# Decoder layer on one core: heads innermost in the q/k projection, wide score rows in three 64-row terms

## The chip, the cores and the metric

The kernel runs on one core of one Trainium2 chip. The metric is the device time of one execution in microseconds; lower is better. Before the change three runs took 2687.8, 2689.57 and 2690.87 us, so the median is 2689.57 us. Times inside the profile are microseconds from the first instruction of one profiled execution.

## The reference, cut to what matters

Four sequences of 1024 tokens and 1024 features go through three residual blocks, each followed by a layer norm: self-attention, cross-attention to a context, and a feed-forward product quantised to fp8. Only the first is touched:

```
q = (x @ Wq).reshape(b, t, 16, 64);  k, v = the same with 4 heads
q, k = rope(q), rope(k)          # first and second 32 features of a head are rotated as pairs
att = softmax(causal(q k^T / 8)) # 4 query heads share one key head
y = att v;  x = layernorm(x + y @ Wo)
```

All is float32. The kernel keeps that precision by splitting each operand into a high part, rounded to the type fp32r in which the matmuls run, and a low part, the rest. A product is then high x high + low x high + high x low; the term low x low may be there or not.

## The kernel before, in words

The stages follow each other, each an own block of instruction streams for TensorE (PE), VectorE (DVE), ScalarE (ACT), GpSimd (POOL) and the sync engine (SP), which issues every DMA. A block ends for all engines together.

**Projection** (`project_qkv`, lines 176 to 520). Eight blocks of 512 tokens (n), each with six pairs of output tiles: values, keys, and four of queries. A pair is two tiles of 128 columns by 512 tokens; for keys and queries the first tile holds the first 32 features of four heads, the second the other 32. Per pair TensorE runs 8 chunks of contraction, each with 3 terms by 2 tiles, 48 matmuls of 512 columns (line 360). x of the next block is transposed by TensorE in eight chunks of four (line 337), placed in between: one in each of pairs 1 to 4, three in pair 5, one in pair 0 of its own block; each chunk is split by ACT (line 401, high) and DVE (line 453, low), and at most two chunks wait to be split. After a pair DVE makes four products with the cosine and sine tables (line 469), POOL adds them up in twos (lines 513, 514), ACT writes the high part into the one buffer `split` (line 412) and DVE the low part (line 480). ACT waits before its write until the previous pair's stores have landed (lines 404, 405). In ACT's order that split stands before the split of the x chunk of the same pair.

SP stores the four quarters of `split` with one DMA each to `qT_all` or `kT_all` (line 294). The 128 partitions are 4 heads by 32 features, and the destination is walked in that order:

```python
dst = heads.rearrange("(x s e f) t -> s e x f t", s=2, e=2, f=HALF)[s, e, first:first + GROUP, :, cols]
```

so its outermost size is 4 heads, then 32 features, then 512 tokens (2 KB). In HBM a head is 128 rows: 64 high, 64 low. Values go out another way (line 286). SP's order is by pair: in pair 1 the eight loads of x of the next block (line 265), each half waiting for the transposes that free its place, then in each pair the stores of the pair before. In pair 5 of block 6 SP also loads keys and four tiles of queries for attention (lines 322 to 324).

**Attention** (`attention`, lines 573 to 824). Sixteen groups (sequence by key head); a group has eight units, tiles of 128 queries taken in the order `TILES = (7, 0, 6, 1, 5, 2, 4, 3)`; tile t sees t + 1 key tiles, so a row of scores is (t + 1) x 128 keys wide. Each unit has four rows, one for each query head. The order of the instructions is a written string for each engine (line 533): S scores, T transposes, V product with values, M maximum, E exponential, H and L high and low split, N scaling.

A row of scores (lines 711 to 715) uses a query tile whose 128 partitions hold 64 high and 64 low rows, against keys of which the high half stands in both partition halves (part 0), and the low half likewise (part 1): two matmuls of 128 contraction rows give all four terms. The code cuts a row at its bank of 512 columns, so tiles 4 to 7 need two banks and four matmuls; a second piece of 128 is widened to 256 columns. A small matmul adds the causal mask (line 714). There are two score buffers of two banks; DVE's maximum (line 781) and ACT's exponential (line 755) read a row.

A query tile is one DMA (line 126), four tiles form a ring, and the load of a unit is issued when the scores of the unit four before are done.

Of the kernel before, what the change touches and what calls it, by code (L numbers as in the profile page):

```python
# [85 lines left out]
class Staging:  # L86
# [2 lines left out]


    PAIRS = 2 + HKV
    Q_TILES = 4
    OUTPUT_CHUNKS = 5
    CONTEXT_TILES = 4

    def __init__(self, nc, ctx):
        sem = lambda name: ctx.enter_context(nc.semaphore(name))

        def overlay(*tensors):

# [4 lines left out]
        self.kT, self.qT = overlay(("kT0", [P, 2, T], F32R), ("qT", [P, self.Q_TILES, GROUP, P], F32R))  # L105
# [9 lines left out]
        self.k_loaded = sem("k_loaded")  # L115
        self.q_loaded = [sem(f"q_loaded{i}") for i in range(self.Q_TILES)]
        self.wo_loaded = [sem(f"wo_loaded{i}") for i in range(self.OUTPUT_CHUNKS)]
        self.y_loaded = sem("first_y_loaded")
        self.cross_w_loaded = sem("xw_loaded")
        self.bias_loaded = sem("xbias_loaded")  # L120
        self.context_loaded = [sem(f"c_loaded{i}") for i in range(self.CONTEXT_TILES)]

    def load_q(self, sp, qT, group, t, v):
        r = v % self.Q_TILES
        rows = slice(group * GROUP * P, (group + 1) * GROUP * P)
        sp.dma_start(self.qT[:, r].bitcast(F32), qT[rows, t * P:(t + 1) * P].rearrange("(h p) t -> p h t", p=P))\
            .then_inc(self.q_loaded[r], 16)

    def load_k(self, sp, kT, group, to=None):
        to = self.kT if to is None else to  # L130
        for half in range(2):
            sp.dma_start(to[half * DH:(half + 1) * DH].bitcast(F32),
                         kT[group * P:(group + 1) * P, :].rearrange("(s d) t -> d s t", d=DH)).then_inc(self.k_loaded, 16)

    def load_wo(self, sp, wo, k):

# [37 lines left out]


def project_qkv(nc, K, staging, semaphores, x, w_qkv, rope_cos, rope_sin, qT_out, kT_out, v_out):

    with ExitStack() as ctx:  # L180
# [78 lines left out]
        def _(sp):  # L259
# [14 lines left out]
            def store(q, s):  # L274
# [15 lines left out]
                sp.wait_ge(ready, q + 1)  # L290
                heads, first = (kT_out, b * HKV) if pair == KEYS else (qT_out, b * H + (pair - QUERIES) * GROUP)
                for e in range(2):
                    dst = heads.rearrange("(x s e f) t -> s e x f t", s=2, e=2, f=HALF)[s, e, first:first + GROUP, :, cols]
                    sp.dma_start(dst, split[:, e, s, :].bitcast(F32)).then_inc(stored, 16)

            load_x(0, 0)
# [9 lines left out]
            for n in range(NB):  # L306
                for pair in range(PAIRS):
                    q = n * PAIRS + pair
                    if n == 0 and 3 <= pair + 3 < PAIRS:
                        load_w(pair + 3, 0)  # L310
                        load_w(pair + 3, 1)
                    if pair == 1 and n + 1 < NB:
                        load_x(n + 1, 0)
                        load_x(n + 1, 1)
                    if q > 0:
# [2 lines left out]
                    if n == NB - 2 and pair == PAIRS - 1:  # L318
                        for stored in (hi_stored, lo_stored):
                            sp.wait_ge(stored, 2 * PAIRS * 32)  # L320
                        sp.wait_ge(w_lo_ready, 2 * PAIRS)
                        staging.load_k(sp, kT_out, 0)
                        for v in range(staging.Q_TILES):
                            staging.load_q(sp, qT_out, 0, AttentionPlan.TILES[v], v)
            store(PQ - 1, 0)
            store(PQ - 1, 1)
# [246 lines left out]
def attention(nc, K, staging, finished, stores, semaphores, qT_in, kT_in, v_in, wo, yT):  # L573
    with ExitStack() as ctx:
# [46 lines left out]
        def width(n):  # L621
            return (plan.unit(n // GROUP)[1] + 1) * P

        def probabilities(of, n):
            v, h = n // GROUP, n % GROUP
            tt = plan.unit(v)[1]
            slot = (plan.end(v) - tt) % JOBS
            return of[:, slot:slot + tt + 1, h, :]
# [4 lines left out]
        def _(sp):  # L633
# [28 lines left out]
            def load_next():  # L662
# [4 lines left out]
                for k in range(staging.OUTPUT_CHUNKS):  # L667
                    staging.load_wo(sp, wo, k)

            load_k(1)  # L670
            load_v(0)
            load_v(1)
# [23 lines left out]
        def _(pe):  # L696
            def scores(n):
                v, h = n // GROUP, n % GROUP
                group, tt = plan.unit(v)
                if h == 0:  # L700
                    pe.wait_ge(q_loaded[v % Q_RING], (v // Q_RING + 1) * 16)
                    if v % UNITS == 0:
                        pe.wait_ge(k_loaded, (group + 1) * 32)
                after(pe, exp_done, n - S_RING + 1)
                out = ps_s[n % S_RING]
                banks = 1 + tt // CHUNK
                for m in range(banks):
                    first = m * BANK
                    wide = max(min(width(n) - first, BANK), 2 * P)
                    for part in range(2):  # L710
                        nc.tensor.matmul(out[:, first:first + wide], qT[:, v % Q_RING, h, :],  # L711
                                         kT[group % 2][:, part, first:first + wide],
                                         start=(part == 0), stop=(part == 1 and m < banks - 1))
                nc.tensor.matmul(out[:, width(n) - P:width(n)], K.ident_h[:], K.mask[:], start=False, stop=True)\  # L714
                    .then_inc(s_done, 1)

# [32 lines left out]
        def _(act):  # L749
            def exponential(n):  # L750
                v = n // GROUP
                act.wait_ge(max_ready, n + 1)
                if n % GROUP == 0:
                    after(act, p_transposed, plan.end(v) - JOBS + 1)
                nc.scalar.activation(probabilities(prob, n), ps_s[n % S_RING][:, 0:width(n)].rearrange("p (j k) -> p j k", k=P),  # L755
                                     ACT.Exp, bias=neg_max[:, n % ROWS:n % ROWS + 1], accum_out=row_sum[:, n % ROWS:n % ROWS + 1])\
                    .then_inc(exp_done, 1)

# [19 lines left out]
        def _(dve):  # L778
            def maximum(n):
                dve.wait_ge(s_done, n + 1)  # L780
                nc.vector.tensor_reduce(neg_max[:, n % ROWS:n % ROWS + 1], ps_s[n % S_RING][:, 0:width(n)], axis=AX.X, op=ALU.max,  # L781
                                        negate=True).then_inc(max_ready, 1)

            def reciprocal(m):
# [1157 lines left out]


# [13 lines left out]
```

## Time and profile before

| | |
|---|---|
| profiled execution, its own time | 2688.87 us |
| its span | 2687.1 us |
| median of three runs | 2689.57 us |
| mean granted TensorE clock | 0.946 of full speed |
| busy: PE, PE weight loads, DVE, ACT, POOL | 2436.7, 1945.0, 1620.3, 1187.2, 883.1 us |
| projection, by TensorE's instructions | about 10 to 723 us |
| attention, by TensorE's instructions | 757 to about 1600 us |

Busy time is the union of an engine's instructions; DMA issues do not count. TensorE's matmuls overlap: the distance from one start to the next is what one costs, and the recorded length of one is longer. A row of a timeline can merge several instructions (x2, x4); the time in square brackets is the idle time before it and what ended it. "PEq" is TensorE's sequencer: the engine came out of the end of a block.

### The profile page before, as it was taken

The page shows a single profiled execution, that of the slowest core. Times are in us where ns is not written, and L with a number is a line of the kernel's source. Part 1 is how long each engine was busy: PE and PEld are TensorE (multiplying, and loading weights), DVE is VectorE, ACT ScalarE, POOL GpSimd, SP SyncE. Part 2 cuts the span into 40 slices and gives each one's busy share as a digit, 9 for nine tenths or more (in the row PEclk, how much of TensorE's full clock was granted, in tenths as well). Part 3 has the DMA queues.
Part 4 walks back from the last instruction along what each step waited for, and adds up shares of the span by engine and source line. Part 5 has one row for each costly group of instructions (what it writes and reads, how often), then busy time and mean ns, then how long its engine had stood idle before and what let it go on. Part 6 is the DMA issues. An engine that isn't in the chain of part 4 may idle for free. (4 is left out here: it accounts for less than half of the span.)

```text
span 2687.1 us, 35293 instructions
## 1 busy us (share of the span) xinstructions
PE 2436.7 (91%) x13050; PEld 1945.0 (72%) x13065; DVE 1620.3 (60%) x2673; ACT 1187.2 (44%) x2287; POOL 883.1 (33%) x930
## 2 busy tenths in 40 slices
PE   7788778878769999999999979999989999999797
PEld 6576566757658887887888867888867878888543
DVE  4332222223268989888888877644445555565698
ACT  2111111011059999999999972100133222221298
POOL 0111111111136666666666642111110101010297
PEclk9899898889979999999999989999988999999899
DMA  6223322333234444444444445443321222212265
GB/s 203 94 75 98 99 92 77 102 101 94 79 102 118 116 103 120 112 110 111 118 114 107 105 116 194 174 164 127 124 86 63 75 83 75 83 63 79 105 224 205
DMA packets 234378, 301.67 MB, mean 112 GB/s; under 512 B 13536, under 2 KB 154848, under 8 KB 234208
## 3 DMA queue, kind: packets, MB, share of 16 engines
q1 hardware_dynamic: 234208, 299.42, 35.4%
q8 instruction: 104, 1.70, 0.3%
q14 instruction: 66, 0.54, 0.1%
HBM read 165.15 MB, written 117.44 MB: 105 GB/s over the span
## 5 line engine op out<-in xcount | busy, mean ns | idle before, releaser
L808 POOL TENSOR_SCALAR prob<-prob,factor 128x640 f32<-128x640 f32 (+7 forms) x512 | 376.1, 747 | 297.7 <-DVE factor L787 297.6
L781 DVE TENSOR_REDUCE neg_max<-ps_s 128x1 f32<-128x640 f32 (+7 forms) x512 | 386.3, 754 | 92.6 <-PE ps_s L714 86.2
L711 PE MATMUL ps_s<-kT,qT 128*128 128x512 f32 (+2 forms) x1536 | 384.0, 361 | 38.2 <-PEq L180 33.8
L755 ACT ACTIVATE prob<-ps_s,neg_max 128x640 f32<-128x640 f32 (+7 forms) x512 | 382.1, 747 | 54.1 <-DVE neg_max L781 47.9
L791 DVE TENSOR_TENSOR pT_lo<-ps_t,pT_hi 128x512 fp32r<-128x512 f32 x576 | 382.4, 680 | 4.3 <-ACT pT_hi L762 3.4
L762 ACT ACTIVATE pT_hi<-ps_t 128x512 fp32r<-128x512 f32 x576 | 337.1, 601 | 14.3 <-PE ps_t L723 10.6
L711 PEld LDWEIGHTS ps_s<-kT,qT 128*128 128x128 f32 x1536 | 270.1, 190 | 98.3 <-issue 44.8
L723 PE MATMUL ps_t<-ident_r,prob_words 128*128 128x128 f32 x2304 | 270.8, 248 | 1.1 <-DVE pT_lo L791 0.2
L513 POOL TENSOR_TENSOR product<-product 128x512 f32<-128x512 f32 x40 | 51.5, 1289 | 640.9 <-DVE product L469 640.9
L736 PE MATMUL ps_o<-pT_hi,v_sb 128*128 128x512 f32 x576 | 259.4, 450 | 1.2 <-ACT y_both L767 0.9
L360 PE MATMUL ps_w<-xT_hi,w_qkv_hi 128*128 128x512 f32 x768 | 255.8, 416 | 0.7 <-DVE w_qkv_lo L448 0.7
L412 ACT ACTIVATE split<-product 128x1024 fp32r<-128x1024 f32 x40 | 42.5, 1062 | 482.4 <-DMA qT_all<-split 285.1
L360 PE MATMUL ps_w<-xT_hi,w_qkv_lo 128*128 128x512 f32 x768 | 247.4, 404 | 0.0
L723 PEld LDWEIGHTS ps_t<-ident_r,prob_words 128*128 128x128 f32 x2304 | 231.1, 141 | 21.0 <-issue 2.5
L360 PE MATMUL ps_w<-xT_lo,w_qkv_hi 128*128 128x512 f32 x768 | 245.0, 401 | 0.0
L736 PE MATMUL ps_o<-pT_lo,v_sb 128*128 128x512 f32 x576 | 227.0, 394 | 0.0
L453 DVE TENSOR_TENSOR xT_lo<-ps_x,xT_hi 128x512 fp32r<-128x512 f32 x64 | 43.4, 689 | 284.7 <-ACT xT_hi L401 284.2
L360 PEld LDWEIGHTS ps_w<-xT_hi,w_qkv_lo 128*128 128x128 f32 x768 | 151.8, 198 | 33.8
L360 PEld LDWEIGHTS ps_w<-xT_lo,w_qkv_hi 128*128 128x128 f32 x768 | 150.3, 196 | 33.2
L814 POOL TENSOR_TENSOR y_sb<-y_both,y_low 64x512 f32<-64x512 f32 x128 | 164.6, 1286 | 24.6 <-DMA y_low<-y_both 24.5
L996 PE MATMUL ps_out<-wo_hi,y_hi 128*128 128x512 f32 x512 | 159.4, 393 | 12.9 <-DVE y_lo L1079 12.8
L360 PEld LDWEIGHTS ps_w<-xT_hi,w_qkv_hi 128*128 128x128 f32 x768 | 145.9, 198 | 26.8 <-issue 0.9
(167 smaller groups left out, 4142.2 us busy)
## 6 DMA issues: line engine op xcount, KB each, us to landing
qT_all<-split SPq DMA_DIRECT2D x128, 256.0 KB
qT<-qT_all SPq DMA_DIRECT2D x128, 256.0 KB, 3.1
x_in<-x SPq DMA_DIRECT2D x64, 512.0 KB, 3.3
x_in<-in_x SPq DMA_DIRECT2D x64, 256.0 KB, 5.3
kT<-kT_all SPq DMA_DIRECT2D x32, 512.0 KB, 7.0
y_low<-y_both SPq DMA_DIRECT2D x128, 128.0 KB, 2.2
yT<-y_sb SPq DMA_DIRECT2D x128, 128.0 KB, 2.9
x_res<-in_x SPq DMA_DIRECT2D x32, 512.0 KB, 3.5
```

The source lines that it names most:

```text
L360: last = nc.tensor.matmul(ps_w[q % 2][:, c * BANK:(c + 1) * BANK], w[:, pair, k, c, :], xs[:, slot(n, k), :], start=(k == 0 and s == 0), s ...
L513: nc.gpsimd.tensor_tensor(product[:, 0, :], product[:, 0, :], product[:, 1, :], ALU.subtract)
L711: nc.tensor.matmul(out[:, first:first + wide], qT[:, v % Q_RING, h, :], kT[group % 2][:, part, first:first + wide], start=(part == 0), sto ...
L723: last = nc.tensor.transpose(ps_t[k % T_RING][:, h * P:(h + 1) * P].bitcast(F32R), prob_words[:, k % JOBS, h, :], K.ident_r[:])
L736: last = nc.tensor.matmul(ps_o[:], v_sb[:, group % 2, j].rearrange("p e d -> p (e d)"), pT[:, k % PT, :], start=(j == 0 and part == 0), st ...
L755: nc.scalar.activation(probabilities(prob, n), ps_s[n % S_RING][:, 0:width(n)].rearrange("p (j k) -> p j k", k=P), ACT.Exp, bias=neg_max[: ...
L762: nc.scalar.activation(pT_hi[:, k % PT, :], ps_t[k % T_RING][:], ACT.Copy).then_inc(pT_hi_ready, 1)
L781: nc.vector.tensor_reduce(neg_max[:, n % ROWS:n % ROWS + 1], ps_s[n % S_RING][:, 0:width(n)], axis=AX.X, op=ALU.max, negate=True).then_inc ...
L791: nc.vector.tensor_tensor(pT_lo[:, k % PT, :], ps_t[k % T_RING][:], pT_hi[:, k % PT, :].bitcast(F32), ALU.subtract)\
L808: nc.gpsimd.tensor_scalar(row, row, factor[:, n % ROWS:n % ROWS + 1], 1.0, ALU.mult, ALU.mult).then_inc(p_normed, 1)
L814: nc.gpsimd.tensor_tensor(y_sb[:, r, :], y_both[0:DH, r, :], y_low[:, r, :], ALU.add).then_inc(y_ready, 1)
L996: last = nc.tensor.matmul(ps[t % 2][:, cols], y[:, t % 2, k, :], w[:, k, cols], start=(k == 0 and s == 0), stop=(k == KD - 1 and s == 2))
```

## The change

1. The columns of the q and k weights, the rotary tables and the store go by feature, then head, where they went by head, then feature. Partition p of a tile is head p mod 4, feature p div 4. The destination of a store is walked as 32 features, 4 heads, 512 tokens.
2. SP issues the loads of x of the next block in pair 0, where it did so in pair 1.
3. Score rows of 512 keys or more (tiles 3 to 7) are computed as three terms of 64 contraction rows: high x high, low x high, high x low. The row is cut in the middle; the left half uses partitions 0 to 63 of queries and keys, the right half partitions 64 to 127. The row is placed so that the cut falls on the border of its two banks. Narrower rows keep two matmuls of 128 contraction rows.
4. A query tile for that has two slots of 128 columns for each head: for wide rows high and low stand in both partition halves; for narrow rows the first slot alone is used, as before. A tile is loaded by two DMAs; the ring has three tiles, of which two are loaded before the projection ends and the third at the start of attention. Keys get two semaphores in place of one.

```diff
-    Q_TILES = 4
+    Q_TILES, Q_EARLY = 3, 2
...
     def load_q(self, sp, qT, group, t, v):
         r = v % self.Q_TILES
-        rows = slice(group * GROUP * P, (group + 1) * GROUP * P)
-        sp.dma_start(self.qT[:, r].bitcast(F32), qT[rows, t * P:(t + 1) * P].rearrange("(h p) t -> p h t", p=P))\
-            .then_inc(self.q_loaded[r], 16)
+        heads = qT[group * GROUP * P:(group + 1) * GROUP * P, t * P:(t + 1) * P]
+        for half in range(2):
+            to = self.qT[half * DH:(half + 1) * DH, r].bitcast(F32)
+            if t < CHUNK - 1:
+                sp.dma_start(to[:, :, 0, :], heads.rearrange("(h s d) t -> s d h t", s=2, d=DH)[half]).then_inc(self.q_loaded[r], 16)
+            else:
+                sp.dma_start(to.rearrange("d h s t -> d (h s) t"), heads.rearrange("(x d) t -> d x t", d=DH))\
+                    .then_inc(self.q_loaded[r], 16)
...
-                    dst = heads.rearrange("(x s e f) t -> s e x f t", s=2, e=2, f=HALF)[s, e, first:first + GROUP, :, cols]
+                    dst = heads.rearrange("(x s e f) t -> s e f x t", s=2, e=2, f=HALF)[s, e, :, first:first + GROUP, cols]
...
-                    if pair == 1 and n + 1 < NB:
+                    if pair == 0 and n + 1 < NB:
                         load_x(n + 1, 0)
                         load_x(n + 1, 1)
...
-                        for v in range(staging.Q_TILES):
+                        for v in range(staging.Q_EARLY):
...
+        def row_of_scores(n):
+
+            first = BANK - width(n) // 2 if width(n) >= BANK else 0
+            return ps_s[n % S_RING][:, first:first + width(n)]
...
+            for v in range(staging.Q_EARLY, Q_RING):
+                load_q(v)
             load_k(1)
...
-                out = ps_s[n % S_RING]
-                banks = 1 + tt // CHUNK
-                for m in range(banks):
-                    first = m * BANK
-                    wide = max(min(width(n) - first, BANK), 2 * P)
+                out = row_of_scores(n)
+                q = qT[:, v % Q_RING, h]
+                if tt < CHUNK - 1:
                     for part in range(2):
-                        nc.tensor.matmul(out[:, first:first + wide], qT[:, v % Q_RING, h, :],
-                                         kT[group % 2][:, part, first:first + wide],
-                                         start=(part == 0), stop=(part == 1 and m < banks - 1))
+                        nc.tensor.matmul(ps_s[n % S_RING][:, 0:max(width(n), 2 * P)], q[:, 0, :], kT[group % 2][:, part, 0:max(width(n), 2 * P)],
+                                         start=(part == 0), stop=False)
+                else:
+                    for term, (q_part, k_part) in enumerate(((0, 0), (1, 0), (0, 1))):
+                        for half in range(2):
+                            rows = slice(half * DH, (half + 1) * DH)
+                            cols = slice(half * width(n) // 2, (half + 1) * width(n) // 2)
+                            nc.tensor.matmul(out[:, cols], q[rows, q_part, :], kT[group % 2][rows, k_part, cols],
+                                             start=(term == 0), stop=(term == 2 and half == 0))
...
-    angle = np.tile(angle, (P // HALF, 1))
+    angle = np.repeat(angle, P // HALF, axis=0)
...
-    halves = lambda w: w.reshape(D, -1, GROUP, 2, HALF).transpose(1, 0, 3, 2, 4).reshape(-1, D, 2 * P)
+    halves = lambda w: w.reshape(D, -1, GROUP, 2, HALF).transpose(1, 0, 3, 4, 2).reshape(-1, D, 2 * P)
```

The maximum and the exponential read `row_of_scores(n)` in place of the first columns of the buffer.

## Rows read from the trace of the kernel before

**Rows 1.** Two stretches: us; busy us (instructions) per engine; clock, DMA share, GB/s.

```profile
400.00:500.00 100.00, 75.86 (x334) 62.02 (x335) 25.98 (x38) 12.30 (x18) 12.69 (x10) 0.87 0.31 102
1200.00:1300.00 100.00, 99.79 (x671) 80.69 (x671) 89.63 (x165) 91.84 (x213) 67.05 (x80) 1.00 0.44 114
```

**Rows 2.** Waits over the whole span (us in total, times, longest).

```profile
ACT split L412 <- DMA qT_all<-split: 285.1, 24, 14.3
...
PE ps_x L337 <- DMA x_in<-in_x: 74.2, 8, 10.4
...
PE ps_x L337 <- DVE xT_lo L453: 56.4, 8, 8.6
...
PE ps_s L711 <- PEq L180: 33.8, 1, 33.8
```

**Rows 3.** Timeline of ScalarE in the third block (start, length, what, idle before).

```profile
251.59 1.06 ACT L412 ACTIVATE split<-product 128x1024 fp32r<-128x1024 f32 x1 [13.48 <-DMA kT_all<-split]
...
266.63 1.07 ACT L412 ACTIVATE split<-product 128x1024 fp32r<-128x1024 f32 x1 [13.49 <-DMA qT_all<-split]
```

**Rows 4.** Two stretches of 2 us: a v store, then a q store.

```profile
229.00:231.00 2.00, 2.00 (x11) 1.65 (x10) 0.00 (x0) 0.00 (x0) 0.00 (x0) 1.00 0.99 265
260.00:262.00 2.00, 2.00 (x10) 1.66 (x9) 0.00 (x0) 0.00 (x0) 0.20 (x1) 1.00 0.26 102
```

**Rows 5.** Timeline of SP's queue: the x load of a block.

```profile
209.12 7.30 SPq L265 DMA_DIRECT2D x_in<-in_x  x8
```

**Rows 6.** Timeline of TensorE in the projection: first, third and last block.

```profile
32.19 0.80 PE L346 MATMUL ps_v<-ident_r,vT_words 128*128 128x128 f32 x8
...
247.86 0.45 PE L337 MATMUL ps_x<-ident_r,x_words 128*128 128x128 f32 x4
...
259.14 0.46 PE L337 MATMUL ps_x<-ident_r,x_words 128*128 128x128 f32 x4
...
722.12 0.62 PE L360 MATMUL ps_w<-xT_hi,w_qkv_lo 128*128 128x512 f32 x2
722.57 0.61 PE L360 MATMUL ps_w<-xT_lo,w_qkv_hi 128*128 128x512 f32 x2
```

**Rows 7.** Timeline at the handover to attention: ScalarE, VectorE, TensorE.

```profile
751.99 1.06 ACT L412 ACTIVATE split<-product 128x1024 fp32r<-128x1024 f32 x1 [14.01 <-DMA qT_all<-split]
...
753.07 1.23 DVE L480 TENSOR_TENSOR split<-product,split 128x1024 fp32r<-128x1024 f32 x1 [11.25 <-ACT split L412]
...
757.02 2.04 PE L711 MATMUL ps_s<-kT,qT 128*128 128x512 f32 x4 [33.83 <-PEq L180]
```

**Rows 8.** Groups by line (count; busy us, mean ns of one; idle before).

```profile
L469 DVE TENSOR_TENSOR product<-ps_w,cos_sb 128x512 f32<-128x512 f32 x80 | 54.8, 686 | 52.0 <-PE ps_w L360 50.2
L513 POOL TENSOR_TENSOR product<-product 128x512 f32<-128x512 f32 x40 | 51.5, 1289 | 640.9 <-DVE product L469 640.9
```

**Rows 9.** Timeline of TensorE in attention, within one group.

```profile
1225.04 0.81 PE L723 MATMUL ps_t<-ident_r,prob_words 128*128 128x128 f32 x8
1225.69 0.46 PE L736 MATMUL ps_o<-pT_hi,v_sb 128*128 128x512 f32 x1
1225.99 0.39 PE L736 MATMUL ps_o<-pT_lo,v_sb 128*128 128x512 f32 x1
1226.22 1.09 PE L711 MATMUL ps_s<-kT,qT 128*128 128x512 f32 x4
...
1230.32 0.40 PE L711 MATMUL ps_s<-kT,qT 128*128 128x256 f32 x2
1230.56 0.23 PE L714 MATMUL ps_s<-mask,ident_h 128*128 128x128 bf16 x1
```

**Rows 10.** Groups by line and form, TensorE, 830 to 1480 us.

```profile
L736 PE MATMUL ps_o<-pT_lo,v_sb 128*128 128x512 f32 x455 | 179.3, 394 | 0.0
L714 PE MATMUL ps_s<-mask,ident_h 128*128 128x128 bf16 x404 | 92.7, 229 | 0.0
```

**Rows 11.** The q loads of line 126.

```profile
DMA to landing us min/median/max: 2.7/3.1/12.8
```

More of the change, by code:

```diff
@@ L104, in __init__ @@
         self.weights, self.product = overlay(("w_qkv_in", [P, 2, KD, 2 * P], F32), ("product", [P, 4, BANK], F32))
-        self.kT, self.qT = overlay(("kT0", [P, 2, T], F32R), ("qT", [P, self.Q_TILES, GROUP, P], F32R))
+        self.kT, self.qT = overlay(("kT0", [P, 2, T], F32R), ("qT", [P, self.Q_TILES, GROUP, 2, P], F32R))
         self.wo, self.y = overlay(("wo_in", [P, self.OUTPUT_CHUNKS, D], F32), ("first_y", [P, KD, P], F32))
@@ L113, in __init__ @@
         self.bias = ctx.enter_context(nc.sbuf_tensor("xbias", [P, 2], F32))
-        self.k_loaded = sem("k_loaded")
+        self.k_loaded = [sem(f"k_loaded{i}") for i in range(2)]
         self.q_loaded = [sem(f"q_loaded{i}") for i in range(self.Q_TILES)]
@@ L132, in load_k @@
             sp.dma_start(to[half * DH:(half + 1) * DH].bitcast(F32),
-                         kT[group * P:(group + 1) * P, :].rearrange("(s d) t -> d s t", d=DH)).then_inc(self.k_loaded, 16)
+                         kT[group * P:(group + 1) * P, :].rearrange("(s d) t -> d s t", d=DH)).then_inc(self.k_loaded[group % 2], 16)
     def load_wo(self, sp, wo, k):
@@ L700, in scores @@
                 if h == 0:
-                    pe.wait_ge(q_loaded[v % Q_RING], (v // Q_RING + 1) * 16)
+                    pe.wait_ge(q_loaded[v % Q_RING], (v // Q_RING + 1) * 32)
                     if v % UNITS == 0:
-                        pe.wait_ge(k_loaded, (group + 1) * 32)
+                        pe.wait_ge(k_loaded[group % 2], (group // 2 + 1) * 32)
                 after(pe, exp_done, n - S_RING + 1)
-                out = ps_s[n % S_RING]
-                banks = 1 + tt // CHUNK
-                for m in range(banks):
-                    first = m * BANK
-                    wide = max(min(width(n) - first, BANK), 2 * P)
-                    for part in range(2):
-                        nc.tensor.matmul(out[:, first:first + wide], qT[:, v % Q_RING, h, :],
-                                         kT[group % 2][:, part, first:first + wide],
-                                         start=(part == 0), stop=(part == 1 and m < banks - 1))
+                out = row_of_scores(n)
+                q = qT[:, v % Q_RING, h]
+                if tt < CHUNK - 1:
+                    for part in range(2):
+                        nc.tensor.matmul(ps_s[n % S_RING][:, 0:max(width(n), 2 * P)], q[:, 0, :], kT[group % 2][:, part, 0:max(width(n), 2 * P)],
[7 more added lines that the diff above has]
+                                             start=(term == 0), stop=(term == 2 and half == 0))
                 nc.tensor.matmul(out[:, width(n) - P:width(n)], K.ident_h[:], K.mask[:], start=False, stop=True)\
@@ L754, in exponential @@
                     after(act, p_transposed, plan.end(v) - JOBS + 1)
-                nc.scalar.activation(probabilities(prob, n), ps_s[n % S_RING][:, 0:width(n)].rearrange("p (j k) -> p j k", k=P),
+                nc.scalar.activation(probabilities(prob, n), row_of_scores(n).rearrange("p (j k) -> p j k", k=P),
                                      ACT.Exp, bias=neg_max[:, n % ROWS:n % ROWS + 1], accum_out=row_sum[:, n % ROWS:n % ROWS + 1])\
@@ L780, in maximum @@
                 dve.wait_ge(s_done, n + 1)
-                nc.vector.tensor_reduce(neg_max[:, n % ROWS:n % ROWS + 1], ps_s[n % S_RING][:, 0:width(n)], axis=AX.X, op=ALU.max,
+                nc.vector.tensor_reduce(neg_max[:, n % ROWS:n % ROWS + 1], row_of_scores(n), axis=AX.X, op=ALU.max,
                                         negate=True).then_inc(max_ready, 1)
```

## The prediction

> **What bounds the kernel now.** I read the profile in four steps: busy time by stretch, then who waited for whom, then the timelines of the stretches that stood out, then what the DMA engines moved there. The two stretches that the change touches are unlike. In the projection (0 to 723 us) TensorE is busy only three quarters of the time and its mean granted clock is 0.87; in attention (757 to about 1600 us) it is busy 99.8% at clock 1.00, with ScalarE at 91.8% and VectorE at 89.6% close behind [rows 1].
>
> The list of waits says what TensorE lacks. It sits idle 74.2 us before transposes of x, for the DMA of x, 56.4 us before such transposes for xT_lo, and once 33.8 us between projection and attention; ScalarE waits 285.1 us for q stores [rows 2]. These are one chain. ScalarE's split of a pair goes into the only `split` buffer, so it waits until the previous pair's stores have landed: two splits stand 15.0 us apart, 13.5 of them waiting for the DMA [rows 3]. TensorE needs only 11.3 us for a pair [rows 6]. So the stores run behind TensorE over pairs 1 to 5, ScalarE comes late to the splits of x queued behind, and TensorE stops. SP is held in the same stores and issues the next x load at 209.12 [rows 5], so x is late too. At the end TensorE is through two pairs ahead of the stores, which makes the 33.8 us.
>
> Why the stores are slow: while they run the DMA engines are 0.26 busy at 102 GB/s; the store of v moves as many bytes at 0.99 busy and 265 GB/s [rows 4]. 0.26 is four engines of 16, and four is the outermost size of the store's destination (heads, then rotary frequencies). That reading is an inference; no other store here has four outermost.
>
> **Stores and x load, part by part.** The new order makes the outermost size 32 and leaves bytes and 2 KB pieces as they are. Bounds: nothing gained (15.0 us a pair), or v's pace. I take v's pace, the nearest row: 1 MB at 265 GB/s is 4.0 us. The Trainium skill (DMA: Bandwidth & Descriptors, "Why a DMA increments its semaphore by 16 and not by 1") gives a DMA the largest number of engines up to 16 that divides the outermost sizes of both sides; 4 before fits the 0.26 of the trace, and by it the new store would get 16, which no run shows yet.
>
> What would be late next? After a pair's last matmul come four products of 0.69 and two rotations of 1.29 [rows 8], the split of 1.06 and its low part of 1.23 [rows 7]: 7.6 us, then 4.0 of stores and about 2 to land, 13.6 in all. The next pair's split needs the buffer 11.3 + 2.7 + 2.6 = 16.6 us after the same point. So 3 us are spare; the new store could run at 7 us and TensorE would still set the pace.
>
> The x load moves from pair 1 to pair 0, ahead of the last q store of the block before. Its eight DMAs cost 7.3 us of SP's queue [rows 5]; the first four can go before the block begins, the rest when the eighth chunk is transposed (about 1.4 us in), so SP is free at about 5 us and that store is ready only at 6.5. Nothing new waits. In the first block the load also passes two weight loads that are needed 30 us later. x is wanted 15 us into the block; issued from 3 us ahead of it, 2 MB at v's pace of 265 GB/s take 7.9 us: landed by about 11, so the DMA wait goes.
>
> The projection without stalls: a pair with one chunk of transposes takes 11.28 us; of it eight steps of three 0.45 us pairs of matmuls are 8 x 1.36 = 10.89, so the chunk is 0.39 [rows 6]. A block is 48 x 1.36 + 8 x 0.39 + 0.7 for v = 69.1 us. From v's transposes of block 0 (32.19) to the end (723.2) it took 691.0 us; seven blocks and the last 38 steps without chunks take 483.7 + 52.4 = 536. That is 155 us saved: 120 of idle time (the two waits less the 10 at the start) and 35 of matmuls at a lowered clock after each stop.
>
> The handover: from the start of the last split to attention's first matmul it is 5.0 us [rows 7], before it 2.7 of products and 2.6 of rotations: 10.5 instead of 33.8, saving 23. Projection and handover together: 178 us.
>
> The order of columns, the rope table and the weights are only relabelled: same instructions, same shapes, cost nothing.
>
> **Score rows.** Per group of 32 rows, 12 keep their two matmuls. The 20 rows of 512 to 1024 keys had 2 or 4 matmuls on 128 contraction rows and get 6 on 64, each with its weight load, each half as wide as the row. Before, streaming at 0.23 us per 512 columns and 0.12 per 256 [rows 9], 384 in proportion, rows of 512 to 1024 take 0.46, 0.70, 0.70, 0.82 and 0.93: 3.61 (640 is padded to 768). There are 64 of each width in the kernel. No row of this trace has a 64-row matmul, so I bound three things.
>
> If the halves run beside each other, a term takes the larger of half the width and of two weight loads. Load pace: transposes, 128 columns each, go at 0.081 us a piece; 256-column matmuls at 0.12 [rows 9]. At 0.081 the five widths sum to 2.8, saving 0.8 x 64 = 52 us. At 0.12 all five are 0.72, 3.6: nothing saved. I take the middle, 0.10: terms of 0.20, 0.20, 0.20, 0.205 and 0.23 sum to 3.1, saving 33 us.
>
> If the halves run one after the other, 6 x (0.12 + 0.146 + 0.176 + 0.205 + 0.23) = 5.25, costing 1.64 x 64 = 105 us.
>
> Each of the 320 wide rows enters and leaves the 64-row form, 640 switches. Between nothing and 0.24 us each: the 0.16 by which a matmul's recorded 394 ns exceeds its 0.23 pace [rows 10], plus the 0.07 that a first 512-column matmul takes longer after a transpose (0.30 against 0.23, rows 9). The nearest row is that 0.07; about half of the wide rows pay it on entry already, so I take 160 entries and 320 exits, 35 us. So attention nets 0, between -52 and +260.
>
> The Trainium skill (TensorEngine Tiling (Array Packing), "Tiling Modes", Key Properties) says that changing the tiling mode, not only the tile, drains TensorE; that speaks for the upper end of the switch, 640 x 0.24 = 154 us, and by it attention would be 121 us longer. No row here shows a switch.
>
> A quicker TensorE cannot be used to the full: ScalarE is 91.8% busy, so at most 8% of 840 us is open, and the orders of the four engines are fixed. A slower TensorE counts in full.
>
> q tiles are fetched one unit later (ring of three) and twice as large for wide rows. In 650 us 404 rows, 101 units, pass, 6.4 us each [rows 10]; a load issued three units ahead has about 12.9 us, and landing took 3.1 [rows 11], twice that with two DMAs. Eight more issues a group are 4 us of SP's queue per 51. Hidden; if not, a few us at the start.
>
> **Sum.** The profiled execution took 2688.87 us (span 2687.1), 0.7 below the median, so no correction. 2688.9 - 155 - 23 + 0 = 2511 us. Later stages are untouched.
>
> **The rivals.**
> A, the forecast: 2511, with its own range 2475 to 2550.
> B, loads at 0.081 and free switches: -45 after what ScalarE lets through, 2466. For it: the transposes' pace. Against it: six loads a row.
> C, each switch empties the array: +60 to +125, 2571 to 2636. For it: a matmul's record outlasts its pace by 0.16. Against it: full-width forms of different length follow each other without such a gap.
> D, the change does not do what it says: the halves run one after the other, and each switch costs 0.24: 105 + 154 = 259 against 178 gained, 2770, slower. It turns slower once attention loses more than 178 us, 0.56 us a wide row. With serial halves alone it is 2616.
> E, the new store takes over 7 us a pair, or the x load delays it, and half of the 120 us of stops remain: 2571.
>
> **How the numbers follow.** A 0.42, B 0.20, C 0.21, D 0.07 (0.03 of it slower than before), E 0.10. The time is A's. The range 2455 to 2625 holds A, B, E and most of C. Faster 0.96, same 0.01, slower 0.03; within 0.2% (5 us) is what a measurement can't tell from none.
>
> **What would show it.** Right: splits of `product` 11.3 us apart, DMA share near 0.9 in a q store, no TensorE wait before x transposes, clock near 1.00 after the first 40 us, attention's first matmul near 580 us. For the score rows: the second half's matmul starts well under a half's streaming time after the first; wide rows take 0.6 to 0.7 us whatever their width; attention lasts as long as before, 840 us. Wrong: a half starts only when the other has streamed (D), a gap over 0.15 us at the mask or before the first half (C), or the splits still wait for q stores (E).

## The result, and the profile after

The changed kernel takes 2525.8 us (median of 4 runs, 2524.5 to 2529.7) against 2688.9: ratio 0.9395, 95% interval 0.9379 to 0.9411. That is 163 us less, where the forecast was 178 less, 2511. The time came from where it was expected, and a piece of it was lost where nothing was expected:

| us in the profiled execution | before | after | change | forecast |
|---|---|---|---|---|
| attention's first score matmul starts at | 757.0 | 578.3 | -178.7 | -178 |
| from there to the mask of the last score row | 825.4 | 840.2 | +14.8 | 0 |
| span | 2687.1 | 2522.7 | -164.4 | -178 |

What comes after attention took the same time to within 1 us.

Two stretches of the changed kernel, in the projection and in attention (us; busy us and instructions of PE, PEld, DVE, ACT, POOL; clock, DMA share, GB/s):

```profile
400.00:500.00 100.00, 100.00 (x472) 82.75 (x471) 37.64 (x53) 15.60 (x21) 20.35 (x16) 1.00 0.33 114
700.00:800.00 100.00, 99.78 (x748) 73.30 (x747) 88.26 (x162) 90.32 (x205) 62.93 (x76) 1.00 0.61 136
```

Against [rows 1], TensorE does 472 matmuls in 100 us of projection where it did 334, at a granted clock of 1.00 where it was 0.87. In attention it is as full as before, at the same clock; a busy share cannot tell whether the time is used well. The DMA share went from 0.44 to 0.61.

Its list of waits (us in total, times, longest), the lines that answer to [rows 2]:

```profile
ACT split L418 <- POOL product L520: 349.9, 40, 12.3
...
PE ps_s L729 <- PEq L186: 9.6, 1, 9.6
...
PE ps_x L343 <- DMA x_in<-in_x: 9.4, 2, 9.0
```

The wait for q stores is gone: each of the 40 splits now waits for its rotation on GpSimd, which is the normal wait for TensorE's own output. The wait for x is down from 74.2 to 9.4 us, 9.0 of them at the start of the kernel. The wait for `xT_lo` in the projection is down from 56.4 to 0.9. The wait at the handover is 9.6, where 10.5 was forecast. The timeline of ScalarE in the third block (start, length, what, idle before) shows the new pace:

```profile
196.31 1.06 ACT L418 ACTIVATE split<-product 128x1024 fp32r<-128x1024 f32 x1 [9.73 <-POOL product L520]
...
207.58 1.06 ACT L418 ACTIVATE split<-product 128x1024 fp32r<-128x1024 f32 x1 [9.72 <-POOL product L520]
```

The splits stand 11.27 us apart, which is TensorE's pitch in [rows 6]; they stood 15.0 apart in [rows 3]. The stretches of 2 us in which a q store runs, with the columns of the first fence, and the time from issue to landing of all q and k stores:

```profile
210.00:212.00 2.00, 2.00 (x10) 1.65 (x10) 0.98 (x1) 0.00 (x0) 0.00 (x0) 1.00 0.63 236
212.00:214.00 2.00, 2.00 (x11) 1.65 (x10) 0.36 (x1) 0.00 (x0) 0.00 (x0) 1.00 0.71 262
```

```profile
DMA to landing us min/median/max: 2.4/2.5/4.7
```

The q store now moves 236 to 262 GB/s, the pace of v's store in [rows 4], with the engines 0.63 to 0.71 busy. It was forecast at v's pace and at a share near 0.9: the pace came, the share did not need to. The packets in the traces say why. A q store moves 512 packets of 2 KB, which take 87 ns each on average; v's store moves 2048 packets of 512 bytes at 30 ns. Spread over sixteen engines that is 2.8 us of work for q and 3.8 for v, and both were through in about 4. The packets also count the engines: besides its data, each DMA of a q store has 4 packets of 4 bytes before the change and 16 after it, and the data of one store took 12.4 us before and 3.9 after.

### The profile page after: what moved, and what is told of

Its sections match the earlier page's. It is cut to its first block and busy times, and to the rows that moved or that the text cites. A ratio compares the mean times of both kernels' runs of the same rounds, so it can differ in the third digit from the quotient of the medians.

```text
span 2522.7 us, 36957 instructions
## 1 busy us (share of the span) xinstructions
PE 2416.5 (96%) x13818; PEld 1872.4 (74%) x13833; DVE 1622.2 (64%) x2673; ACT 1191.9 (47%) x2287; POOL 885.2 (35%) x930
## 5 line engine op out<-in xcount | busy, mean ns | idle before, releaser
L729 PE MATMUL ps_s<-kT,qT 64*128 64x448 f32 (+4 forms) x1920 | 256.2, 372 | 11.8 <-PEq L186 9.6
L366 PE MATMUL ps_w<-xT_hi,w_qkv_hi 128*128 128x512 f32 x768 | 243.0, 398 | 1.1 <-DVE w_qkv_lo L454 1.1
L366 PE MATMUL ps_w<-xT_hi,w_qkv_lo 128*128 128x512 f32 x768 | 238.0, 391 | 0.0
L366 PE MATMUL ps_w<-xT_lo,w_qkv_hi 128*128 128x512 f32 x768 | 237.5, 390 | 0.0
L729 PEld LDWEIGHTS ps_s<-kT,qT 64*128 64x128 f32 x1920 | 149.9, 186 | 94.5 <-issue 74.6
L366 PEld LDWEIGHTS ps_w<-xT_lo,w_qkv_hi 128*128 128x128 f32 x768 | 144.7, 188 | 30.9
L366 PEld LDWEIGHTS ps_w<-xT_hi,w_qkv_lo 128*128 128x128 f32 x768 | 144.7, 188 | 30.8
L1013 PE MATMUL ps_out<-wo_lo,y_hi 128*128 128x512 f32 x512 | 158.7, 391 | 0.0
L366 PEld LDWEIGHTS ps_w<-xT_hi,w_qkv_hi 128*128 128x128 f32 x768 | 139.2, 188 | 26.1 <-issue 1.3
```

The costliest lines, as they stand in the source:

```text
L366: last = nc.tensor.matmul(ps_w[q % 2][:, c * BANK:(c + 1) * BANK], w[:, pair, k, c, :], xs[:, slot(n, k), :], start=(k == 0 and s == 0), s ...
L729: nc.tensor.matmul(out[:, cols], q[rows, q_part, :], kT[group % 2][rows, k_part, cols], start=(term == 0), stop=(term == 2 and half == 0))
L1013: last = nc.tensor.matmul(ps[t % 2][:, cols], y[:, t % 2, k, :], w[:, k, cols], start=(k == 0 and s == 0), stop=(k == KD - 1 and s == 2))
```

## Experiments

The gain of 179 us before attention and the loss of 15 in it were taken apart separately. Ten kernels ran; where a diff says "columns", it is these three lines, which put the heads innermost:

```diff
-                    dst = heads.rearrange("(x s e f) t -> s e x f t", ...)[s, e, first:first + GROUP, :, cols]
+                    dst = heads.rearrange("(x s e f) t -> s e f x t", ...)[s, e, :, first:first + GROUP, cols]
-    angle = np.tile(angle, (P // HALF, 1))
+    angle = np.repeat(angle, P // HALF, axis=0)
-    halves = lambda w: w.reshape(D, -1, GROUP, 2, HALF).transpose(1, 0, 3, 2, 4).reshape(-1, D, 2 * P)
+    halves = lambda w: w.reshape(D, -1, GROUP, 2, HALF).transpose(1, 0, 3, 4, 2).reshape(-1, D, 2 * P)
```

**The projection's part alone.** The kernel before, with "columns" and

```diff
-                    if pair == 1 and n + 1 < NB:
+                    if pair == 0 and n + 1 < NB:
```

> The changed kernel with the score rows and the q loads of before (128 contraction rows, one DMA a tile, ring of four): the projection's part of the change alone. Theory S: the 15 us that attention lost (825 us before, 840 after, from the first score matmul to the last mask) come from the 64-row form itself, about 0.19 us of switches and 0.10 us of an uncovered first weight load a wide row. Theory L: they come from the q loads, twice the bytes and a ring of three. Both give attention 825 us and 2511 us in all here. If it stays at 2526, attention's 15 us come from something that the projection left behind, and neither holds.

2512.0 us, ratio 0.9341 [0.9327, 0.9355]. First score matmul at 578.3, attention 825.2 us long. The whole gain lies here, and without the new rows it is 14 us larger: the rows are a loss.

**The rows alone.** The kernel before with the changed kernel's q loads, ring and score rows, on the old order of columns and the old x load:

```diff
-    Q_TILES = 4
+    Q_TILES, Q_EARLY = 3, 2
...
+                    for term, (q_part, k_part) in enumerate(((0, 0), (1, 0), (0, 1))):
+                        for half in range(2):
```

> The kernel before with the new score rows and q loads alone; columns, stores and x loads as before. Both theories: attention 840 us in place of 825, the projection as before, 2704 us, a ratio of 1.0055. If the parts helped each other, it would be above 2710; if the rows gain where the projection does not disturb them, below 2689.

2707.0 us, 1.0068 [1.0051, 1.0085]. Attention 844.3 us: a loss of 18.9 us by itself. That is 4 more than behind the new projection; what makes the difference was not found.

**The store alone.** The kernel before with "columns"; the x load stays in pair 1.

> The kernel before with the new order of columns and the new store alone; x loads in pair 1 and score rows as before. Theory: the slow store was the root of both waits, because SP comes late to the x load only through the stores. With stores of 4 us SP reaches the x load about 8 us into the block and the first half lands at about 15, just when it is wanted: at most 1 us a block is left, 2511 to 2520 us. Rival: the x load is a cause of its own, and its wait of 64 us with the lowered clock after it, about 17, stays: about 2590 us.

2518.4 us, 0.9361 [0.9348, 0.9375]. The first score matmul starts at 583.2, 5 us later than with the x load moved as well. So, up to that matmul, the order of columns is worth 174 us, and the x load another 5 behind it.

**The x load alone.** The kernel before with the x load in pair 0.

> The kernel before with the x loads moved to pair 0 alone. Theory: the chain of stores sets the block's period (five stores of 15 us and that of the values), so the wait moves from the x load to the split of x and nothing is gained: 2680 to 2690 us. Rival: the x wait is a cause of its own: 64 us of waits and about 17 of lowered clock go, about 2608 us.

2645.6 us, 0.9838 [0.9822, 0.9855]: 43 us gained, between both theories, and neither had it. Its timeline of ScalarE over one block says why (columns as above):

```profile
209.74 1.09 ACT L409 ACTIVATE split<-ps_v 128x512 fp32r<-128x512 f32 x2 [15.52 <-DMA qT_all<-split]
...
219.24 1.06 ACT L412 ACTIVATE split<-product 128x1024 fp32r<-128x1024 f32 x1 [7.93 <-DMA v_all<-split]
...
234.25 1.06 ACT L412 ACTIVATE split<-product 128x1024 fp32r<-128x1024 f32 x1 [13.46 <-DMA kT_all<-split]
...
249.30 1.06 ACT L412 ACTIVATE split<-product 128x1024 fp32r<-128x1024 f32 x1 [13.50 <-DMA qT_all<-split]
```

Five gaps of a block are bound by the slow stores at 15.0 us, as before. The sixth, from values to keys, was not: in the kernel before it is 16.5 us (311.99 to 328.49 in the lines below), because TensorE had been stopped by x (the line at 314.63) and its product was late; here it is 9.5. A block takes 85.2 us (209.74 to 294.99, the next split of values) where it took 91.9 (the splits of keys at 236.56 and 328.49); seven times 6.7 is 47, and the first score matmul comes 45.9 us earlier.

```profile
311.99 1.08 ACT L409 ACTIVATE split<-ps_v 128x512 fp32r<-128x512 f32 x2 [14.26 <-DMA qT_all<-split]
...
314.63 0.75 PE L337 MATMUL ps_x<-ident_r,x_words 128*128 128x128 f32 x4 [9.82 <-DMA x_in<-in_x]
...
328.49 1.06 ACT L412 ACTIVATE split<-product 128x1024 fp32r<-128x1024 f32 x1 [12.48 <-POOL product L514]
```

TensorE's own stop moved on, from x to `xT_lo`, which ScalarE's queue behind the waiting splits makes late; in the x-load kernel's timeline of TensorE:

```profile
267.28 0.75 PE L337 MATMUL ps_x<-ident_r,x_words 128*128 128x128 f32 x4 [13.66 <-DVE xT_lo L453]
```

**Another store with many outermost rows, in the old order of addresses.** If four engines of sixteen worked because four was the outermost size, then one DMA for each head, with the head's 32 rotary frequencies outermost, must speed the stores up without moving a column. The kernel before with

```diff
-                    sp.dma_start(dst, split[:, e, s, :].bitcast(F32)).then_inc(stored, 16)
+                    for h in range(GROUP):
+                        sp.dma_start(dst[h], split[h * HALF:(h + 1) * HALF, e, s, :].bitcast(F32)).then_inc(stored, 16)
```

and the counts of `stored` to suit; the x load in pair 1.

> The kernel before with columns and order of addresses as before, but each store of a quarter cut into four DMAs, one for each head, so that the outermost size is 32 features. Theory: the old store ran on four engines because its outermost size was four; cut like this it runs at the pace of the value store (DMA share above 0.8 in a store), and what is left is SP's queue, 16 issues of 0.5 us a pair: 2505 to 2540 us. Rival: what made the new store fast is that neighbouring partitions now go to rows 128 apart in HBM (heads innermost); then this kernel stays at 102 GB/s and about 2690 us.

2554.2 us, 0.9498 [0.9484, 0.9512]: 134 us gained, less than expected. The share was expected above 0.8 and did not get there. A q store in its stretches of 2 us:

```profile
214.00:216.00 2.00, 2.00 (x10) 1.67 (x9) 0.92 (x1) 0.00 (x0) 0.00 (x0) 1.00 0.61 143
216.00:218.00 2.00, 2.00 (x10) 1.67 (x9) 0.43 (x1) 0.00 (x0) 0.00 (x0) 1.00 0.56 136
```

The share is 0.56 to 0.61 where it was 0.26 [rows 4], and each of its DMAs has 16 of the 4-byte packets where it had 4, with the order of addresses as before: the outermost size was what held the store back. The Trainium skill (DMA: Bandwidth & Descriptors, "Why a DMA increments its semaphore by 16 and not by 1") has the number of engines as the largest up to 16 that divides the outermost sizes; the packet counts of this run and of the changed kernel agree with it, with 16 where the outermost size is 32 and 4 where it is 4. The rate is only 134 to 143 GB/s. What holds this version is the next thing along, SP's queue in its timeline:

```profile
201.33 8.51 SPq L299 DMA_DIRECT2D kT_all<-split  x16
212.60 43.09 SPq L299 DMA_DIRECT2D qT_all<-split  x64
255.74 4.01 SPq L269 DMA_DIRECT2D x_in<-in_x  x8
```

The sixteen issues of a pair stand 0.47 us apart and take 8.5 us, and the data of the store at 201.33 spans 8.6. The x load comes after them: TensorE waits 28 us for x beyond the wait at the start. The expectation named this queue, but reckoned with a smaller loss.

**What of attention's loss is the loads.** The projection's part, with the changed kernel's q loads and ring, but every row computed in the old form from slot 0; in wide rows that leaves the low parts of q out:

```diff
-    Q_TILES = 4
+    Q_TILES, Q_EARLY = 3, 2
...
-                        nc.tensor.matmul(out[:, first:first + wide], qT[:, v % Q_RING, h, :],
+                        nc.tensor.matmul(out[:, first:first + wide], qT[:, v % Q_RING, h, 0, :],
```

> The changed kernel with its q loads and its ring of three, but with all score rows in the 128-row form of before; for wide rows the second slot of the tile is left unread, so that high parts are multiplied twice and the low parts of q are left out. Theory S (the 64-row form costs): attention 825 us, 2511 us in all. Theory L (the q loads cost): attention 840 us, 2526 us.

2513.1 us, 0.9349 [0.9335, 0.9363]. That is 1.1 us more than the projection's part alone, and the intervals overlap. In the profiled execution attention took 829.3 us against 825.2, but that execution was the slowest of four (2517.2 us, the others 2512.6 to 2513.5). So the loads cost some 4 us at most, and whether they cost anything is not shown; the 64-row form cost 11 to 15. The DMA share in attention is that of the changed kernel:

```profile
700.00:800.00 100.00, 99.77 (x668) 80.76 (x669) 89.70 (x164) 91.47 (x209) 64.28 (x78) 1.00 0.62 139
```

**The price of a switch.** A wide row of 1024 keys in the changed kernel's timeline of TensorE, with a matmul on v before it and a transpose after it:

```profile
1002.15 0.40 PE L753 MATMUL ps_o<-pT_lo,v_sb 128*128 128x512 f32 x1
1002.48 0.96 PE L729 MATMUL ps_s<-kT,qT 64*128 64x512 f32 x6
1003.38 0.23 PE L731 MATMUL ps_s<-mask,ident_h 128*128 128x128 bf16 x1
1003.41 0.52 PE L740 MATMUL ps_t<-ident_r,prob_words 128*128 128x128 f32 x4
```

and a row of 1024 keys in the projection's-part kernel, where it has four matmuls on 128 contraction rows:

```profile
995.67 0.39 PE L736 MATMUL ps_o<-pT_lo,v_sb 128*128 128x512 f32 x1
995.90 1.09 PE L711 MATMUL ps_s<-kT,qT 128*128 128x512 f32 x4
996.83 0.23 PE L714 MATMUL ps_s<-mask,ident_h 128*128 128x128 bf16 x1
```

Six matmuls of 512 columns from start to mask take 0.90 us; four in the old form take 0.93. Six at 0.227 would be 1.36, so the halves do run beside each other, and the three terms ought to take 0.68. The records of the single matmuls say where the other 0.22 is: the first term holds 0.332 us before the second starts, where the later one holds 0.227, and the last holds 0.326 before the mask (in the old row the mask starts 0.24 after the last matmul of 512 columns). And 0.33 us lie between the start of the matmul on v and the first half (1002.15 to 1002.48), where [rows 9] has 0.23 (1225.99 to 1226.22). So a wide row pays about 0.095 on entering the form, 0.105 in its first term, whose weights are loaded with nothing beside them, and about 0.095 on leaving it (0.093 to 0.102 on average of each width): some 0.29 us, much the same at every width. The loads, in the timeline of TensorE's weight loads, are not ahead:

```profile
1001.93 0.19 PEld L753 LDWEIGHTS ps_o<-pT_lo,v_sb 128*128 128x128 f32 x1
1002.48 0.53 PEld L729 LDWEIGHTS ps_s<-kT,qT 64*128 64x128 f32 x6 [0.36 <-issue]
1003.37 0.10 PEld L731 LDWEIGHTS ps_s<-mask,ident_h 128*128 128x128 bf16 x1 [0.36 <-issue]
```

The first load of the wide row starts when its first half does, after 0.36 us in which no load ran. In the kernel before, the first load of a wide row starts 0.23 us ahead of its matmul at the median. The mask's load starts with the mask in both kernels, so it says nothing about the way out. To test the price, each wide row was made to leave the form and come back once more, by one more mask after the first term:

```diff
                             nc.tensor.matmul(out[:, cols], q[rows, q_part, :], kT[group % 2][rows, k_part, cols],
                                              start=(term == 0), stop=(term == 2 and half == 0))
+                        if term == 0:
+                            nc.tensor.matmul(out[:, width(n) - P:width(n)], K.ident_h[:], K.mask[:], start=False, stop=False)
```

> The changed kernel with the causal mask added a second time, in wide rows, right after the first of the three terms: two more switches between the 64-row and the 128-row form, one more first load that nothing covers, and one small matmul a row. Theory S: 320 x (0.19 + 0.10 + 0.04) = 107 us more, 2633 us. Rival: switches are free and the six weight loads a row are what costs; then only the extra matmul counts, 320 x 0.04 = 13 us, 2539 us.

2644.1 us, 0.9833 [0.9819, 0.9848]. Attention 959.0, 118.8 us longer: 0.371 us for each of 320 rows, where 0.334 was expected. In the trace an extra round is 0.095 out, 0.04 of mask, 0.12 back in and 0.105 of uncovered load, 0.36.

```profile
1001.69 0.50 PE L729 MATMUL ps_s<-kT,qT 64*128 64x512 f32 x2
1002.12 0.23 PE L732 MATMUL ps_s<-mask,ident_h 128*128 128x128 bf16 x1
1002.28 0.73 PE L729 MATMUL ps_s<-kT,qT 64*128 64x512 f32 x4
1002.94 0.23 PE L733 MATMUL ps_s<-mask,ident_h 128*128 128x128 bf16 x1
```

The mask starts 0.43 us after the start of a term that streams for 0.227, and the next term 0.16 after the mask, where a matmul of the mask's own form follows it by 0.04.

**Where the price is largest.** A fixed price less a saving that grows with the columns saved must depend on the width. The time that a row took, on average over 650 us of attention's middle, is counted to the start of its mask; it begins at the start of the matmul before the row plus the usual pace of that one (0.23 us for a matmul on v, 0.086 for a transpose, 0.04 for a mask), so that a late entry is in it:

| keys of the row | 512 | 640 | 768 | 896 | 1024 |
|---|---|---|---|---|---|
| before, ns | 504 | 738 | 816 | 858 | 962 |
| after, ns | 650 | 734 | 853 | 909 | 993 |
| change | +146 | -4 | +37 | +51 | +31 |

The sum is 261 ns; with 64 rows of each width 16.7 us. Counted row by row over the whole of attention, the wide rows took 15.8 us longer than before and the rest 1 us less, which is the 14.8 that attention lost. Rows of 512 keys save least, 0.11 us of streaming (256 columns fewer, 768 in place of 1024, at 0.227 us per 512), and lose most; rows of 640 save most, as they were padded. The changed kernel with those rows alone as before:

```diff
-            first = BANK - width(n) // 2 if width(n) >= BANK else 0
+            first = BANK - width(n) // 2 if width(n) > BANK else 0
...
-                if tt < CHUNK - 1:
+                if tt < CHUNK:
```

(and the same in the q load)

> The changed kernel, but rows of 512 keys are computed as before (two matmuls of 128 contraction rows) and rows of 640 to 1024 stay in three terms of 64. Theory (the loss of a wide row is a fixed price of about 0.29 us less what its streaming saves, so it depends on the width: in the changed kernel's trace a 512 row takes 146 ns longer than before, a 640 row 4 ns less, the others 31 to 51 ns longer): 64 rows give back 9.3 us, attention 840.2 - 9.3 = 831 us, time 2516. Rival (the loss is the same for each wide row, 15 us over 320 rows, from the larger q loads and the form alike): 64 rows give back 3 us, attention 837 us, time 2523.

2518.0 us, 0.9368 [0.9355, 0.938]. Attention 831.8, 8.4 us shorter than the changed kernel's: near the 9.3 expected from the widths, far from the rival's 3.

**Two rows in one stretch.** If the switch is the price, two wide rows between two switches halve it. The changed kernel with the second row's terms put right behind the first's, then both masks:

```diff
+                    for r in (n, n + 1):
+                        out = row_of_scores(r)
...
+                        for term, (q_part, k_part) in enumerate(((0, 0), (1, 0), (0, 1))):
...
+                    for r in (n, n + 1):
+                        nc.tensor.matmul(row_of_scores(r)[:, width(n) - P:width(n)], K.ident_h[:], K.mask[:], start=False, stop=True)\
+                            .then_inc(s_done, 1)
```

> The changed kernel with the wide rows of two heads computed in one go: twelve half-wide matmuls, then the two masks, so one entry and one exit of the 64-row form for two rows. Theory S: 160 times 0.095 in, 0.095 out and 0.105 for the first load are saved, 47 us, so 2479 us, if TensorE never waits. But both score buffers have to be free before the first of the two rows, where the written order lets the exponential of the row before come one step later: TensorE may wait for ScalarE up to 1 us a pair, up to 160 us. It breaks even at 0.3 us a pair. In either case the first half of the second row follows the last of the first by one streaming time (0.11 to 0.23 us), not by 0.3. Rival: the cost is each row's own and not the switch's; then the second row starts as late as the first.

2816.1 us, 1.0468 [1.0451, 1.0486]: 290 us more than the changed kernel. In its timeline of TensorE the pair itself is short, twelve matmuls in 1.58 us against two times 0.90; among its single matmuls, the second row's first half follows the first row's last term by 0.24 us, one streaming time, as the switch theory has it:

```profile
1008.26 0.39 PE L762 MATMUL ps_o<-pT_lo,v_sb 128*128 128x512 f32 x1
1010.22 1.65 PE L728 MATMUL ps_s<-kT,qT 64*128 64x512 f32 x12 [1.57 <-ACT prob L781]
1011.80 0.28 PE L731 MATMUL ps_s<-mask,ident_h 128*128 128x128 bf16 x2
```

But a pair needs both score buffers at once, and TensorE waits 1.57 us for ScalarE's exponential to free the second: 159 such waits, 200.7 of the 296 us by which attention is longer. Two buffers that took turns are now one. In this stretch of attention TensorE is 78.57% busy, at a granted clock of 0.91:

```profile
700.00:800.00 100.00, 78.57 (x558) 60.24 (x556) 63.98 (x117) 65.87 (x151) 47.47 (x57) 0.91 0.46 103
```

**A cut in the middle without the new form.** The changed kernel also stops padding: a row of 640 keys is 2 x 320 in place of 512 + 256. The projection's part with the cut alone, two matmuls of 128 contraction rows for each half:

```diff
-                for m in range(banks):
-                    first = m * BANK
-                    wide = max(min(width(n) - first, BANK), 2 * P)
...
+                    pieces = [(out[:, cols], cols) for cols in (slice(0, width(n) // 2), slice(width(n) // 2, width(n)))]
```

> The projection's part of the change with score rows in the 128-row form, rows over 512 keys cut in the middle instead of at 512: 640 keys are two pieces of 320 in place of 512 and a padded 256. 64 rows times 2 x 256 - 2 x 128 = 256 columns fewer at 0.45 ns: 7 us less than the projection's part alone, 2504 us if that is 2511. Rival: attention is held by ScalarE and VectorE as much as by TensorE, and nothing is gained: 2511.

2507.9 us, 0.9323 [0.9309, 0.9337], the quickest of all. In the trace attention is 4.4 us shorter than with the projection's part alone, where 7 were expected. The intervals of the two overlap, so the gain over it rests on the traces; that it is quicker than the changed kernel and the kernel before does not.

## Why the prediction was right, and where it was not

**The stores, the x load, the projection: right in the time.** 155 us were forecast from a block of 69.1 us without stalls, 23 from the handover; the two together came out at 178.7. The outermost size, an inference then, was shown twice, by the changed order and by one DMA for each head. That the new store came out at v's pace is partly luck: v's row stands for smaller packets at a fuller share, and the forecast share of 0.9 missed. For a pair's stores 4.0 us were counted, and 2 of landing for which no row was named; each of their DMAs landed 2.5 us after its issue at the median, and in the third block the last packet of a store ended at 213.70, 5 us before the next split at 218.86. So there was time to spare, and rival E fell.

**One chain of stores, x and handover: right in the sum, not in its links.** The prediction had the late x follow from the stores that SP was held in. That link held: with the fast stores alone TensorE waited for x only 4 us in all beyond the start. But it was not the only way to bring x in time, and the stores did not set every gap. The x load alone gained 43 us with the slow stores in place: the gap from values to keys was bound by x and not by a store. The two causes overlapped, so either repair alone shows less or more than its share: the store alone 170.5, the x load alone 43, both 177.

**Score rows, terms: right sum, wrong parts.** The step put a load pace of 0.10 us under every term and came to 3.1 us for the five widths. Measured over 650 us: 2.62 of streaming, three times what a later term takes (0.12 to 0.23 us, the time of half the row's columns), and one uncovered first load of 0.105 a row, 0.52 for five: also 3.1. That the two agree is luck. So the loads do not set the pace; two of them, for the two halves, start 3 to 4 ns apart in the trace and run beside each other. The forecast "0.6 to 0.7 us whatever their width" came from that pace and is wrong: the rows take 0.65 to 0.99.

**Score rows, switches: the mis-sized term.** 35 us were taken, 160 entries and 320 exits at 0.07 (480 times 0.07 is 34). Measured at about 0.095 for each, on all 320 rows both ways, they are 61 us; the rows before already paid about 0.038 on average (0.07 behind a transpose or a mask, where 132 of them stand), 12 us, so 49 net. The prediction took half of the entries as paid, because a first matmul after a transpose costs 0.07 anyway. But fewer rows stand there, and the entry behind a transpose costs 0.09 too, with the first term's 0.105 after it. The Trainium skill (TensorEngine Tiling (Array Packing), "Tiling Modes", Key Properties) says that changing the mode drains TensorE. The trace agrees that a switch has its price, at 0.095 us on each side in place of the 0.24 that the prediction's upper end gave to it.

**Score rows, loads: counted as hidden, and hardly more.** They raised the DMA share in attention from 0.45 to 0.62 and cost some 4 us at most. The sum of the other two terms fits without them: -30 on terms and +49 on switches are +19, the table of widths gives +17, and all wide rows together took 15.8 us longer. So the forecast of 0 for attention failed on the switches, sized at 35 and measured at 49 net. Terms and switches did come out near each other, as forecast, but neither was made up as forecast, and that their difference stayed near 15 us is in part luck.

**What the rivals had right.** B's quick loads were there (every term but the first), C's price at each switch was there at 0.19 us a row in place of more, and they nearly cancelled. D, halves one after the other, fell: 0.90 us against 1.36.

## What to carry to other kernels

When a store's buffer is what an engine waits for, look at the DMA share while it runs: a low share with a low rate pointed at the outermost size of the transfer, and one reordering of columns gave 170 us. A smaller form of matmul has to earn its switches row by row: write down the fixed price of going in and out beside the columns saved at each width, and leave the widths alone where the price is larger. And before two steps are joined to share such a price, count the buffers that they need at the same time.

## What the runs showed of the hardware

Weight loads for the two halves of the array's rows overlap: each is recorded at about 184 ns and the two start 3 to 4 ns apart, so terms of 512 columns go at 0.227 us, where the prediction had reckoned with the pace of one load after the other. The Trainium skill (TensorE: Matmul & The Clock Gate, Part 3, "The mechanism") has matmuls of different row groups start about 4 ns apart; the halves' records agree, with 3 ns in the first term of a row and 3 to 10 on average in the later ones, though in the pair of the two-rows kernel the later halves start up to 37 ns apart. Ahead of the change from 128 to 64 contraction rows no weight load is started: in the row shown 0.36 us passed without one, over all wide rows the first load started 2 ns ahead of its matmul at the median, where it was 225 ns in the kernel before, and the first term takes 0.332 us in place of 0.227. On the way back the traces do not tell, as the mask's load starts 4 ns ahead of the mask in either kernel.
